# Selective scan: part of the products with C moved from VectorE to GpSimd

**Trace summary.** The page is one execution under the profiler, slowest core; times in us unless marked ns, Lnnn a source line. Parts: engine busy times, 40 slices in busy tenths (PEclk is TensorE's granted clock), DMA queues, the critical chain, the costliest instruction groups (busy, mean ns, idle before and its releaser), DMA issues. The chain is left out here.

```text
span 1388.4 us, 23968 instructions
## 1 busy us (share of the span) xinstructions
PE 1098.7 (79%) x6776; PEld 844.4 (61%) x6777; DVE 892.6 (64%) x1786; ACT 686.2 (49%) x1527; POOL 561.8 (40%) x882
## 2 busy tenths in 40 slices
PE   1999938899787788888888888873464799999960
PEld 1677733344486677877877778762242766777640
DVE  2577657000396799999999999993466733333327
ACT  1555423343244877778878777770241033333320
POOL 2000004000122778777778877770000046666630
PEclk9989758999898999999999999996555589999985
DMA  6000000111102000000000000003210011111125
GB/s 191 1 1 1 1 1 0 46 45 30 31 0 61 1 1 1 0 0 0 0 0 0 0 0 0 0 1 119 79 30 23 4 31 42 42 43 43 40 60 180
DMA packets 41607, 39.87 MB, mean 29 GB/s; under 512 B 4041, under 2 KB 37474, under 8 KB 41202
## 3 DMA queue, kind: packets, MB, share of 16 engines
q1 hardware_dynamic: 32466, 22.37, 5.7%
q0 software_dynamic: 4608, 9.45, 2.4%
q10 hardware_dynamic: 4496, 7.60, 1.6%
HBM read 30.44 MB, written 8.96 MB: 28 GB/s over the span
## 5 line engine op out<-in xcount | busy, mean ns | idle before, releaser
L1213 DVE TENSOR_TENSOR_SCAN s_hs<-s_dA,bank 128x1024 f32<-128x1024 f32 x128 | 291.8, 2279 | 11.4 <-PE bank L1564 11.4
L1441 POOL TENSOR_SCALAR s_dbuT<-s_dtuT,s_BT 128x256 f32<-128x256 f32 x512 | 239.9, 492 | 11.1 <-ACT s_dtuT L1296 8.9
L1324 ACT ACTIVATE s_dA<-s_dt,aneg 128x255 f32<-128x255 f32 x512 | 213.7, 499 | 0.8 <-DVE s_hs L1213 0.7
L1564 PE MATMUL bank<-const,s_dbuT 128*128 128x128 f32 x1024 | 138.7, 280 | 25.8 <-POOL s_dbuT L1441 25.8
L1221 DVE TENSOR_TENSOR s_hc<-s_hs,bank 128x1024 f32<-128x1024 f32 x128 | 156.1, 1220 | 4.3
L2014 POOL DMA_INDIRECT x_xg<-hf_rows,x_src x72 | 69.7, 968 | 214.9 <-issue 171.5
L1582 PE MATMUL bank<-const,s_hc 128*128 128x128 f32 x1024 | 138.0, 280 | 2.2 <-DVE s_hc L1221 2.2
L1564 PEld LDWEIGHTS bank<-const,s_dbuT 128*128 128x128 f32 x1024 | 118.6, 144 | 32.5 <-issue 26.4
L2054 PE MATMUL bank<-w,x_xT 128*128 x288 | 127.3, 565 | 6.3 <-issue 4.9
L1582 PEld LDWEIGHTS bank<-const,s_hc 128*128 128x128 f32 x1024 | 120.6, 145 | 2.4 <-DVE s_hc L1221 2.4
L2092 ACT ACTIVATE x_a<-bank 128x448 f32<-128x448 f32 x72 | 39.1, 544 | 141.4 <-PE bank L2054 141.4
(11 more groups left out here) (301 smaller groups left out, 2191.5 us busy)
## 6 DMA issues: line engine op xcount, KB each, us to landing
w<-in_w SPq DMA_DIRECT2D x16, 256.0 KB, 3.0
o_yr<-y_rows SPq DMA_DIRECT2D x8, 512.0 KB, 3.9
w<-in_w ACTq DMA_DIRECT2D x1, 3584.0 KB, 13.1
x_res<-in_x SPq DMA_DIRECT2D x4, 512.0 KB
gate<-gates_d SPq DMA_DIRECT2D x2, 1024.0 KB, 5.6
s_gate<-gates_d SPq DMA_DIRECT2D x2, 1024.0 KB, 7.3
hf_rows<-r_rows SPq DMA_DIRECT2D x8, 256.0 KB, 2.2
out<-o_o ACTq DMA_DIRECT2D x8, 256.0 KB, 2.4
```

The costliest lines, as they stand in the source:

```text
L1213: dve.tensor_tensor_scan(flat(hs[:, j % 2]), flat(dA[:, j % RING]), bDbu[j % 2], 0.0, ALU.mult, ALU.add).then_inc(S["scanned"], 1)
L1324: ins = act.activation(dA[:, j % RING, h, n, 1:], dt[:, k, h, 1:], ACT.Exp, scale=m.aneg[:, h, 2 * j + n:2 * j + n + 1])
L1441: ins = pool.tensor_scalar(dbuT[:, j % RING, c, n, :], dtuT[:, k, c, :], BT[:, k, c, 2 * j + n:2 * j + n + 1], 1.0, ALU.mult, ALU.mult)
L1564: mm = pe.transpose(out[:, h, n, c * P:(c + 1) * P], dbuT[:, j % RING, c, n, h * P:(h + 1) * P], ident)
```

**Timings so far.**

| what | value |
|---|---|
| median of three runs | 1399.1 us (1391.31 to 1399.83) |
| profiled execution, its own time | 1390.6 us |
| its span | 1388.4 us |
| stretch 550 to 700 us, inside the scan: VectorE busy | 143.09 us of 150 |
| the same stretch: TensorE busy | 131.43 us |
| the same stretch: ScalarE busy | 120.19 us |
| the same stretch: GpSimd busy | 114.36 us |
| the same stretch: granted TensorE clock | 0.99 |

**Reference program.**

```python
proj = jnp.einsum('bld,od->blo', x, W_in)
x_s, z, B_s, C_s, dt = jnp.split(proj, [256, 512, 528, 544], axis=-1)
x_s = silu(causal_conv(x_s, 4 taps) + conv_b)
dt = softplus(dt @ W_dt.T + b_dt)
A = -exp(A_log)                               # 256 x 16
def step(h, inp):                             # over the 256 tokens
    dt_t, u_t, b_t, c_t = inp
    dA = jnp.exp(dt_t[..., None] * A)
    h = dA * h + dt_t[..., None] * b_t[:, None, :] * u_t[..., None]
    y = jnp.einsum('bdn,bn->bd', h, c_t)      # 16 products with C, summed
    return (h, y)
y = (scan(step) + u * D) * silu(z)
out = layer_norm(residual + y @ W_out.T)
```

**Patch.** GpSimd takes the second product of steps 0, 1 and 3 of each sequence (three of sixteen), at the head of its next step, with rows of C that go through device memory and are broadcast over the partitions by transfers. VectorE and the spreading of C do half the work in these three steps, and TensorE sums GpSimd's products by themselves, two steps later. GpSimd's `residual` moves from step 5 to step 6, behind the inputs made there; `split` and `keep` (a copy) move from step 2 to step 7, behind the inputs made there. ScalarE's and TensorE's jobs for the next sequence are put in another order: half of the convolution moves from step 3 to step 4, the product of u with D is summed one step later, and ScalarE's second preparing step is done in step 1.

```diff
+SHARED = (0, 1, 3)
...
         dbuT = sb("dbuT", [P, RING, NCH, 2, DI])
         hs = sb("hs", [P, 2, NH, 2, L])
         hc = sb("hc", [P, 2, NH, 2, L])
+        Crow = sb("Crow", [P, 2, len(SHARED), L])
+        C_d = nc.dram_tensor("C_rows", (2, len(SHARED), L), F32).ap()
         yz = sb("yz", [P, NCH, DI])
         yzT = sb("yzT", [P, NH, L])
         gate = sb("gate", [P, 2, B, D])
...
                 flat = lambda a: a.rearrange("p h n t -> p (h n t)")
                 dve.wait_ge(S["B_ps"], 8 * b + j + 1)
                 dve.wait_ge(S["dA_ready"], 8 * b + j + 1)
+                if j - 2 in SHARED:
+                    dve.wait_ge(S["shared"], len(SHARED) * b + SHARED.index(j - 2) + 2)
                 dve.tensor_tensor_scan(flat(hs[:, j % 2]), flat(dA[:, j % RING]), bDbu[j % 2], 0.0,
                                        ALU.mult, ALU.add).then_inc(S["scanned"], 1)
 
...
                 dve.wait_ge(S["C_ps"], 8 * b + j + 1)
                 if not (first and j < 2):
                     dve.wait_ge(S["y_part"], 8 * b + j - 1)
-                dve.tensor_tensor(hc[:, j % 2], hs[:, j % 2],
-                                  bC[:, :].rearrange("p (n t) -> p n t", n=2).unsqueeze(1).broadcast_to(
-                                      [P, NH, 2, L]), ALU.mult).then_inc(S["hc_ready"], 1)
+                if j - 2 in SHARED:
+                    dve.wait_ge(S["y_shared"], len(SHARED) * b + SHARED.index(j - 2) + 1)
+                own = 1 if j in SHARED else 2
+                dve.tensor_tensor(hc[:, j % 2, :, 0:own], hs[:, j % 2, :, 0:own],
+                                  bC[:, 0:own * L].rearrange("p (n t) -> p n t", n=own).unsqueeze(1).broadcast_to(
+                                      [P, NH, own, L]), ALU.mult).then_inc(S["hc_ready"], 1)
 
             def body(b, k, first, prepares):
                 for j in range(SCAN_J):
                     recur(b, j)
-                    if not first:
+                    if not first and j != 3:
                         finish(j, b - 1, 1 - k)
                     if prepares and j == 4:
                         lesser(b + 1)
                     times_C(b, j, first)
+                    if not first and j == 3:
+                        finish(j, b - 1, 1 - k)
 
             def last(b, k):
                 for j in range(SCAN_J):
...
                                    scale=m.modT[:, 1, 1, bass.ds(b, 1)]).then_inc(S["h"], 1)
                 if step == 1:
                     act.wait_ge(S["bc_ps"], b + 1)
+                    if not (isinstance(b, int) and b == 0):
+                        act.wait_ge(S["C_kept"], 16 * len(SHARED) * b)
                     act.activation(low[:], bX[:, 0:L], ACT.Identity, bias=ident[:, 32 + RDT:33 + RDT])\
                        .then_inc(S["low"], 1)
                     act.activation(BT[:, k], bX[:, L:L + NCH * NST].rearrange("p (c n) -> p c n", c=NCH),
...
 
             def body(b, k, first, prepares):
                 for j in range(SCAN_J):
+                    if prepares and j in (4, 5):
+                        prepare(j, b + 1, 1 - k)
                     if j + AHEAD < SCAN_J:
                         decays(b, k, j + AHEAD, not (first and j + AHEAD < RING))
                     elif prepares:
                         decays(b + 1, 1 - k, j + AHEAD - SCAN_J, True)
-                    if prepares and j != 2:
-                        prepare(j, b + 1, 1 - k)
+                    if prepares and j == 0:
+                        prepare(0, b + 1, 1 - k)
+                        prepare(0.5, b + 1, 1 - k)
+                    if prepares and j == 1:
+                        prepare(1, b + 1, 1 - k)
+                        prepare(2, b + 1, 1 - k)
                     if not first:
                         finish(j, b - 1, 1 - k)
-                    if prepares and j == 0:
-                        prepare(0.5, b + 1, 1 - k)
-                    if prepares and j == 2:
-                        prepare(j, b + 1, 1 - k)
 
             def last(b, k):
                 for j in range(SCAN_J):
...
                 sp.dma_start(gate[:, i], gate_rows(m, first)).then_inc(S["gate"], 16)
             sp.wait_ge(S["gate"], 32)
 
+            def spread_C(b, k):
+                sp.wait_ge(S["low"], b + 1)
+                if not (isinstance(b, int) and b == 0):
+                    sp.wait_ge(S["C_spread"], 16 * len(SHARED) * b)
+                for i, j in enumerate(SHARED):
+                    row = NST + 2 * j + 1
+                    sp.dma_start(C_d[k, i:i + 1, :], low[row:row + 1, :]).then_inc(S["C_kept"], 16)
+                sp.wait_ge(S["C_kept"], 16 * len(SHARED) * (b + 1))
+                if not (isinstance(b, int) and b <= 1):
+                    sp.wait_ge(S["shared"], len(SHARED) * (b - 1) + 1)
+                for i in range(len(SHARED)):
+                    sp.dma_start(Crow[:, k, i, :], C_d[k, i, :].partition_broadcast(P)).then_inc(S["C_spread"], 16)
+
+            spread_C(0, 0)
+            spread_C(1, 1)
+            with sp.Fori(0, PAIRS - 1, 1) as r:
+                spread_C(2 * r + 2, 0)
+                spread_C(2 * r + 3, 1)
+            sp.wait_ge(S["C_spread"], 16 * len(SHARED) * B)
+
         @block.gpsimd
         def _(pool):
             def split(b, k):
...
                 pool.wait_ge(S["low"], b + 1)
                 pool.wait_ge(S["hi"], b + 1)
                 if not (isinstance(b, int) and b == 0):
-                    pool.wait_ge(S["dbuT"], 8 * b - 2)
+                    pool.wait_ge(S["dbuT"], 8 * b + 3)
                 pause(pool, S["p_passed"])
                 pool.tensor_tensor(r1[64:128, :], low[64:128, :], bc[64:128, k, :], ALU.subtract).then_inc(S["r1"], 1)
                 pool.wait_ge(S["r1"], b + 1)
...
                                                  BT[:, k, c, 2 * j + n:2 * j + n + 1], 1.0, ALU.mult, ALU.mult)
                 ins.then_inc(S["dbuT"], 1)
 
+            def shared_C(b, k, j, first):
+                i = SHARED.index(j)
+                pool.wait_ge(S["C_spread"], 16 * len(SHARED) * (b + 1))
+                pool.wait_ge(S["scanned"], 8 * b + j + 1)
+                if j >= 2 or not first:
+                    pool.wait_ge(S["y_part"], 8 * b + j - 1)
+                if j - 2 in SHARED:
+                    pool.wait_ge(S["y_shared"], len(SHARED) * b + SHARED.index(j - 2) + 1)
+                pool.tensor_tensor(hc[:, j % 2, :, 1], hs[:, j % 2, :, 1],
+                                   Crow[:, k, i, :].unsqueeze(1).broadcast_to([P, NH, L]), ALU.mult)\
+                    .then_inc(S["shared"], 1)
+
             def body(b, k, first, prepares):
                 for j in range(SCAN_J):
+                    if j - 1 in SHARED:
+                        shared_C(b, k, j - 1, first)
                     if prepares and j == 5:
                         times_u(b + 1, 1 - k)
-                    if not first and j == 5:
-                        residual(b - 1)
                     if j + AHEAD < SCAN_J:
                         inputs(b, k, j + AHEAD, not (first and j + AHEAD < RING))
                     elif prepares:
                         inputs(b + 1, 1 - k, j + AHEAD - SCAN_J, True)
-                    if prepares and j == 2:
-                        split(b + 1, 1 - k)
-                        keep(b + 1, 1 - k)
                     if prepares and j == 3:
                         cubic(b + 1)
                     if prepares and j == 4:
                         steps(b + 1, 1 - k)
+                    if not first and j == 6:
+                        residual(b - 1)
+                    if prepares and j == 7:
+                        split(b + 1, 1 - k)
+                        keep(b + 1, 1 - k)
 
             for _ in range(2):
                 pool.sem_inc(S["og"], 1)
             pool.sem_inc(S["done"], 1)
+            pool.sem_inc(S["shared"], 1)
             pool.wait_ge(S["gate"], 32)
             split(0, 0)
             keep(0, 0)
...
                         mm = pe.matmul(bX[:, h * L:(h + 1) * L], m.wdt[32:33 + RDT, h * P:(h + 1) * P],
                                        low[32:33 + RDT, :], start=True, stop=True)
                     mm.then_inc(S["dt_ps"], 1)
-                if step == 3:
+                if step in (3, 3.5):
                     pe.wait_ge(S["abs"], b + 1)
                     pe.wait_ge(S["pos"], b + 1)
-                    for h in range(NH):
+                    for h in range(NH)[:1] if step == 3 else range(NH)[1:]:
                         for tap in range(KCONV):
                             mm = pe.matmul(bX[:, h * L:(h + 1) * L], m.wc[:, tap, h * P:(h + 1) * P],
                                            hT[:, k, tap:tap + L], start=(tap == 0), stop=(tap == KCONV - 1))
-                    mm.then_inc(S["xs_ps"], 1)
+                    if step == 3.5:
+                        mm.then_inc(S["xs_ps"], 1)
                 if step == 4:
                     if not (isinstance(b, int) and b <= 1):
```

(38 more changed lines are left out.)

**Forecast.** VectorE sets the pace in the touched stage, but would stall behind GpSimd's late splitting: 5.2 us stall plus 1.4 crowding against 1.6 saved, about 5 us for each of 15 sequences, 75 us; 1474 us, 8 in 10 between 1415 and 1515.

**Effect.** The kernel now needs 5.6% more time.

The changed kernel takes 1475.7 us (median of 10 runs, 1467.7 to 1479.0) against 1397.9 us before (10 runs): a ratio of 1.056, with a 95% interval of 1.053 to 1.059. It is 78 us slower.

A forecast was written before the change was run, and what follows sets the result against it.

The forecast's parts named there:

- The chain: GpSimd's queue after the fourth step's product: inputs 10 us later, two input sets, residual, third set, splitting, done at 20 us.
- TensorE after its wait: From the end of the splitting of C to the gating product: TensorE needs about 2.5 us more, giving 22.5 us.
- The other side of the comparison: Kernel before: gating product starts 17.3 us after the end of the fourth step's product, with nothing between shortened.
- crowding on TensorE: Early in the sequence, separate sums of shared products and half of the convolution a step later: 1.4 us more.
- The sequence that was read: Sequence of the kernel before whose profile rows gave the forecast's times, with the next sequence's first scan at 763.34.
- the late chain: Gating product at 22.5 us instead of 17.3 after the fourth step's product: a stall of 5.2 us.
- net 5 us a sequence: Stall of 5.2 us and crowding of 1.4 against 1.6 saved: about 5 us for each of 15 sequences, 75 us.
- The saving: Three halved products on VectorE save 1.6 us a sequence, 25 us in all; 1374 us if the splitting ends early enough.

**Why the prediction came out at the measured time, and which terms were off.**

**The main cause.** The splitting of C (`split`, GpSimd's work on the rows of C) moved in GpSimd's in-order queue from the third step of a sequence to the last, behind three sets of inputs and the residual. TensorE's first job of the next sequence, the spreading of these rows over the partitions, needs it, and the sum that VectorE's gating product (`s_yz`) waits for stands behind that job. VectorE then waits 7.1 to 7.2 us in every sequence, where it waited 0.86 us on average before. It is shown from both sides: with the splitting alone put back the changed kernel took 1396.1 us (the kernel before: 1394.8 on the same chip), and with the splitting alone moved the kernel before took 1471.6 us.

**The chain, step by step.** The prediction counted from the end of the fourth step's product: next inputs 10 us later, splitting done after 20, gating product at 22.5. In the trace of the changed kernel, measured from 733.36, where the scan behind that product starts, it was 9.5 (742.90), 19.8 (753.16) and 23.7 (757.10). The product itself ends 0.67 us earlier; counted from there, each is 0.67 us longer. Either way GpSimd's part was right to half a microsecond. It is a chain of order and not an amount of work: with the residual alone put back ahead of the inputs, the time fell to 1437.0 us, by 2.6 us a sequence, which is the residual's length.

**The term that was too small: TensorE after its wait.** It was given 2.5 us from the splitting to the gating product, without a row; it took 3.9. In the kernel before, the spreading, the turning of inputs and the sum took 2.1 us together (733.69 to 735.82), so 2.5 us would have done at that speed. But the eight matmuls of a group take 1.04 us before the wait, and 1.94 and 1.91 after it. The granted clock between 752.5 and 757 us shows the reason:

```profile
742.00:747.00 5.00, 3.64 (x30) 2.89 (x28) 4.93 (x4) 5.00 (x14) 4.10 (x9) 1.00 0.00 0
752.50:757.00 4.50, 3.78 (x18) 3.72 (x19) 0.00 (x0) 0.00 (x0) 4.21 (x8) 0.50 0.00 0
```

(The columns are the stretch, its length, the busy time of TensorE, its weight loads, VectorE, ScalarE and GpSimd, each with its count of instructions, then the clock's share, the transfers' share and GB/s.) After 6.38 us without a matmul TensorE worked at 0.50, its lower level of 1.2 GHz, where before it had 1.00, 2.4 GHz. The slow groups stand in the path, at about 0.9 us more each, and the prediction left this out. The Trainium skill ("TensorE: Matmul & The Clock Gate", section "What's actually happening") has these two levels, the lower one for an engine that has been idle; the trace agrees, with 1.00 before the wait and 0.50 after it.

The other side of the comparison was off as well. The prediction took from the kernel before that the gating product starts 17.3 us after the same point, a wait of 0.38 us included, with nothing between shortened. In the changed kernel the scan ahead of it starts at 747.63, after 14.3 us, and ends after 16.6. Of these 0.8 us less, 0.4 are the old wait; the rest came at `s_least` (a small job of VectorE for the next sequence), after whose start the next product starts 0.58 us later and not 0.99. So the gating product came 6.4 us later than before, and not 5.2, and the wait ahead of it is 7.2 us.

**The term that was too large: crowding on TensorE.** It was put at 1.4 us a sequence, without a row. From the gating product to the scan behind the fourth step's product it took 12.8 us before (735.86 to 748.66), and 12.0 after (721.36 to 733.36; 12.3 in the neighbouring sequences). So of the 1.6 us saved 0.8 to 1.1 were lost. Most of that is VectorE's wait at `s_oshift` (a small job that finishes the sequence before), 0.50 us in this sequence and 0.80 in its neighbours, where it had none. VectorE waits there for ScalarE; ScalarE's queue had itself waited 1.70 us for TensorE shortly before (1.32 in the kernel before), so how much of it is TensorE's crowding stays open.

**The sequence that was read.** It is one of the shorter ones. Two successive sequences before took 31.25 and 30.13 us (first scans at 701.96, 733.21, 763.34), 30.7 on average, and the prediction read the second. So the loss against an average sequence is 0.6 us smaller than against the one that was read.

**The sum.** After the change, the scans behind the fourth step's product in three successive sequences, at 697.72, 733.36 and 769.40, lie 35.6 and 36.0 us apart, 35.8 on average. Against 30.7 that is 5.1 us, and 15 times that are 77 us; measured were 78. The prediction's net 5 us a sequence and 1474 us agree with that, but in part by luck: the late chain was 1.2 us too small, the crowding 0.3 to 0.6 too large, and the shorter sequence made up for the other 0.6.

**The saving was taken for granted.** The prediction said that 25 us would remain if the splitting came early enough. The halves do take 0.69 us and not 1.22. But with the splitting put back nothing was gained (1396.1 against 1394.8 us). The trace of that run accounts for it: of the 1.6 us saved a sequence, `s_least` takes back 0.83 (1.695 us on average against 0.864 before), waiting for GpSimd's `s_small` takes 0.81 (8.1 us in 10 sequences), `s_oshift` 0.50, while the gating product's wait shrinks by 0.77 (from 8.6 us in 10 to 0.9); what is left is 0.2 us. GpSimd's queue, busy 268.7 of 300 us, is then probably the one that sets the pace: its only wait of more than 0.3 us is for the transposed copy of the product with u (1.70 us), which TensorE and ScalarE make from GpSimd's own product. VectorE, busy 282.9 us, is close to it. That last reading rests on the trace of one run and is not shown; taking a product back from GpSimd was not tried.

**What to carry to other kernels.**

When jobs are moved within in-order queues, look at the first job of the next round on every other engine: what it needs should not stand last in its producer's queue, even where that producer has time to spare (GpSimd was busy 229 of 300 us before). Count the chain from the event that starts it to the one that waits, with all jobs that stand ahead in the same queue, and add the slower matmuls that follow if TensorE idles meanwhile. And a product moved to another engine brings only as much as that engine's free time and its side effects allow; here, even with the splitting put back, it brought nothing.

**What the runs showed that was not expected.**

- VectorE's `s_least`, with two SBUF inputs, took 0.67 us beside no GpSimd instruction (after the change at 735.56), 0.86 on average before, and 1.74 us when it started 0.08 us after GpSimd's product of 1.27 us (splitting put back, 722.25 and 722.17). It ended 0.55 us after that product. The scan, whose inputs lie in SBUF and PSUM, kept its 2.28 us in every kernel. The Trainium skill ("SBUF — State Buffer", section "Who interferes with whom") says that a VectorE instruction with two SBUF inputs contends with a GpSimd instruction that reads SBUF; the trace agrees, with 1.74 us against 0.67.
- A stall of TensorE cost more than its own length. In the kernel before with the splitting alone moved, TensorE waited 3.76 us for the splitting, and the next two groups of eight matmuls took 1.92 and 1.78 us in place of 1.04. That is 0.88 and 0.74, so 1.6 us of the 6.1 us that the gating product waits there in a sequence.
